# Sliding-window attention in a two-layer decoder: the reciprocals of the softmax sums, one per tick instead of two

**Profile.** One profiled execution on the slowest core, in us unless ns is written; L12 is line 12 of the kernel. 1 busy time (PEld: TensorE's weight loads), 2 busy tenths in 40 slices (PEclk: granted clock), 3 DMA queues, 4 the chain that ended last, 5 costly groups with the idle time before them and its releaser, 6 DMA issues. The chain is left out here.

```text
span 992.8 us, 19508 instructions
## 1 busy us (share of the span) xinstructions
PE 936.3 (94%) x6591; PEld 778.6 (78%) x6607; DVE 797.6 (80%) x1561; ACT 708.6 (71%) x1970; POOL 359.0 (36%) x323
## 2 busy tenths in 40 slices
PE   8889999999999999999989988889999989999998
PEld 4678888888988988888978866667778789875554
DVE  5999987888888787787857989889999754477885
ACT  5778877878778788777742347598999735448882
POOL 2243333433334333443300120266655310007882
PEclk9999999999999999999999997999999999999999
DMA  7423100000000000201215000000000000008762
GB/s 213 119 67 86 39 24 25 23 23 23 25 23 24 24 23 24 82 23 45 66 21 138 1 1 1 1 2 2 2 3 2 2 2 1 1 27 285 236 223 86
DMA packets 61603, 50.42 MB, mean 51 GB/s; under 512 B 18112, under 2 KB 53056, under 8 KB 61504
## 3 DMA queue, kind: packets, MB, share of 16 engines
q1 hardware_dynamic: 61504, 49.17, 16.8%
HBM read 36.74 MB, written 2.23 MB: 39 GB/s over the span
## 5 line engine op out<-in xcount | busy, mean ns | idle before, releaser
L387 POOL TENSOR_TENSOR roped_q<-roped_q,sin_q 128x512 f32<-128x512 f32 x64 | 81.8, 1279 | 261.8 <-DVE sin_q L569 261.8
L454 ACT ACTIVATE P<-banks,neg_max 128x128 f32<-128x128 f32 x256 | 90.5, 368 | 29.9 <-DVE neg_max L585 29.4
L387 POOL TENSOR_TENSOR roped_k<-roped_k,sin_k 128x512 f32<-128x512 f32 x64 | 83.0, 1297 | 47.6 <-DVE sin_k L569 47.6
L1809 ACT ACTIVATE win_P<-banks,win_neg_max 128x128 f32<-128x128 f32 x256 | 91.2, 382 | 4.9 <-DVE win_neg_max L1896 3.6
L462 ACT ACTIVATE oT_hi<-banks,bv_col 128x512 fp32r<-128x512 f32 x64 | 43.9, 687 | 62.4 <-PE banks L776 60.7
L1742 POOL TENSOR_TENSOR win_P<-win_P,win_inv 128x512 f32<-128x512 f32 x64 | 66.5, 1040 | 53.4 <-DVE win_inv L1901 53.3
L480 ACT ACTIVATE sin_q<-banks 64x512 f32<-64x512 f32 x128 | 76.0, 593 | 3.3 <-PE banks L37 1.1
L480 ACT ACTIVATE sin_k<-banks 64x512 f32<-64x512 f32 x128 | 75.9, 593 | 3.1 <-PE banks L37 0.8
L731 PE MATMUL banks<-WO_lo,oT_hi 128*128 128x256 f32 x256 | 73.3, 286 | 2.3 <-DVE oT_lo L589 2.3
L746 PE MATMUL banks<-roped_k,roped_q 128*128 128x128 f32 x512 | 68.3, 276 | 7.1 <-ACT banks L445 6.9
L568 DVE SCALAR_TENSOR_TENSOR roped_k<-banks,qk_bias,cos 128x512 f32<-128x512 f32 x64 | 48.0, 750 | 30.8 <-ACT sin_k L480 30.5
(11 more groups left out here) (440 smaller groups left out, 3093.6 us busy)
## 6 DMA issues: line engine op xcount, KB each, us to landing
PT<-blocks SPq DMA_DIRECT2D x620, 16.0 KB, 1.8
ret_V<-moe_gate_rows SPq DMA_DIRECT2D x16, 512.0 KB, 5.0
ctx<-moe_gate_rows SPq DMA_DIRECT2D x16, 512.0 KB, 5.2
X<-in_x SPq DMA_DIRECT2D x4, 512.0 KB, 6.9
stage<-in_wqT SPq DMA_DIRECT2D x4, 512.0 KB, 4.1
stage<-in_wvT SPq DMA_DIRECT2D x4, 512.0 KB, 6.5
stage<-in_woT SPq DMA_DIRECT2D x4, 512.0 KB, 5.1
ctx<-in_ctxT SPq DMA_DIRECT2D x4, 512.0 KB, 4.2
```

The lines of the kernel that those rows point to most:

```text
L387: nc.gpsimd.tensor_tensor(roped[w][:, p, :], roped[w][:, p, :], sin_part[w][:], ALU.add).then_inc(roped_sum[w], 1)
L454: ins = nc.scalar.activation(P[:, :, i, :], SC[:, i * 128:(i + 1) * 128].rearrange("p (q n) -> p q n", n=Q), ACT.Exp, bias=neg_max[:, u % ...
L1809: ins = nc.scalar.activation(P[:, h % 2, s, i, :], SC[2 * (h % 2) + s][:, i * 128:(i + 1) * 128], ACT.Exp, bias=neg_max[:, h % 2, at:at + ...
```

**Starting point.**

- device time, median of 3 (lowest to highest): 992.02 us (990.56 to 992.89)
- the profiled execution: its own time, and its span: 994.6 us, 992.8 us
- busy over the span: PE / PE weight loads / DVE / ACT / POOL: 936.3 / 778.6 / 797.6 / 708.6 / 359.0 us
- the reciprocals of the changed line: 64 of 128x4, 646.1 to 787.2 us, median 169 ns
- the products by them on POOL: 64 of 128x512, 646.4 to 787.4 us, median 1040 ns

**Task.**

```python
x = x + _L1_attn_ref(_layernorm(x, axis=-1), L1_attn_w_qkv, L1_attn_w_out)

def _L1_attn_ref(x, w_qkv, w_out):          # WINDOW = 64, NUM_HEADS = 16, HEAD_DIM = 16
    ...
    scores = jnp.einsum('bhnid,bhnjd->bhnij', qc, kc) * scale
    ...
    scores = jnp.where(mask[None, None], scores, jnp.finfo(scores.dtype).min)
    probs = jax.nn.softmax(scores, axis=-1)
    out = jnp.einsum('bhnij,bhnjd->bhnid', probs, vc)
    ...
```

**Modification.** VectorE made two reciprocals per tick, of 128x4 each: that of half 0 at the head of its iteration, and that of half 1 behind the maxima of the next tick and a copy. Now it makes one of 128x8, where that of half 1 stood, and it waits there for the exponentials of both halves. The semaphore counts one per tick, and GpSimd's two products of a tick both wait for it. Nothing else is changed: the products, the transposes and their order stay.

```diff
@@ GpSimd @@
                 for h in range(TICKS):
                     for s in range(2):
-                        pool.wait_ge(inv_ready, 2 * h + s + 1)
+                        pool.wait_ge(inv_ready, h + 1)
                         some = P[:, h % 2, s]
                         nc.gpsimd.tensor_tensor(some, some, inv[:, h % 2, 4 * s:4 * s + 4].rearrange("p (h n) -> p h n", n=1).broadcast_to([128, 4, 128]),
                                                 ALU.mult).then_inc(probs_ready, 1)
@@ VectorE @@
-                def invert(h, s):
-                    dve.wait_ge(exps_done, 2 * h + s + 1)
-                    nc.vector.reciprocal(inv[:, h % 2, 4 * s:4 * s + 4], exp_sum[:, h % 2, 4 * s:4 * s + 4]).then_inc(inv_ready, 1)
+                def invert(h):
+                    dve.wait_ge(exps_done, 2 * h + 2)
+                    nc.vector.reciprocal(inv[:, h % 2, :], exp_sum[:, h % 2, :]).then_inc(inv_ready, 1)
 
@@ VectorE's iteration @@
                 for h in range(TICKS + 7):
                     m, p = h // 4, h % 4
-                    if 0 <= h - 1 < TICKS:
-                        invert(h - 1, 0)
                     if 0 <= h - 3 < TICKS:
                         take_PT(h - 3, 1)
                     if p == 1 and 0 < m < PAIRS + CROSS - 1:
@@
                     if 0 <= h - 2 < TICKS:
                         take_PT(h - 2, 0)
                     if 0 <= h - 1 < TICKS:
-                        invert(h - 1, 1)
+                        invert(h - 1)
```

**Forecast.** No engine alone was taken to bound the ticks: DVE paces the first half about as much as PE, and PE is nearly full in the second. 992.0 less 2 gives 990.0 us, range 987.5 to 992.6.

**Outcome.** Run time went up by 0.85%.

The kernel after takes 1000.91 us (median of 5, 1000.31 to 1002.71), against 992.02 us before; the ratio is 1.0085, with a 95% interval of 1.0074 to 1.0096. That is some 9 us slower (8.9 between the medians, 8.4 by the ratio), where 2 us faster was forecast.

A forecast was written before the change was run, and what follows sets the result against it.

The forecast's parts named there:

- About 2 us gained, as DVE sets the pace in some 14 ticks: VectorE's list in the ticks: one reciprocal fewer saves 0.15 us in each of some 14 ticks, nothing in the other 18.
- The products of half 0 have 1.2 us left before TensorE wants them; no new wait on PE: Tick 16: the later first product ends at 723.99 us, PE takes the first transposes at 725.18; no new PE wait expected.
- POOL's bunched work should still fit: GpSimd in the ticks: filled 12.59 of 17 us at its fullest, so its bunched products should still fit.
- The counter-case: Ticks where POOL also scatters and rounds: products later than transposes, 0.3 us lost in each of 10; about 994 us; slower 0.11.

**Why the prediction was wrong.**

**The main cause.** The change was forecast to save 2 us and cost some 9. With both products of a tick waiting for the second reciprocal, GpSimd runs them back to back, 2.04 us, behind it. VectorE's list has a normalisation of SBUF data there in one tick of four, and small sums of the layer norms in four ticks, and these are held up by GpSimd's products. The copy of the transposed probabilities and the maxima of the next tick come behind them, and TensorE and ScalarE wait for those: TensorE's matmuls for the copies 11.5 us instead of 5.6, ScalarE for the maxima 8.2 us instead of 3.6. Pairing the products alone, with every instruction of VectorE in its old place, gave the whole loss (1001.64 us, ratio 1.0088, against 1.0085 for the change). Putting the held up instructions ahead of the reciprocal in the changed kernel took it from 1000.9 to 988.0 us. The same move took the kernel before from 993.0 to 989.2 us, since some of these instructions were held up there too; measured beside it, the changed kernel with the move took 988.75 us. So with the move in both, the changed kernel takes 0.4 us less than the other in place of 9 us more.

**The books.** The normalisation's 16 instructions went from about 0.63 to 0.885 us each, 4 us in all, and the sums of lines 51 and 53 from 1.6 to 4.9 us, 3.3 in all; together 7.4 us. Between the maxima of the first and of the last tick the kernel before took 138.41 us and the changed one 145.56, 7.15 us more. The intervals between the starts of these maxima, worked out from the two timelines, show where. Ticks are counted from 0, and the interval of a tick is the one that ends as its maxima start. The table has the nine in which the changed kernel is over 0.6 us longer, each with a held up instruction, and five ordinary ones:

```
maxima of tick            3     4     9    17    19    22    23    27    31 |   12    13    14    24    25
before, us             4.52  5.30  5.33  5.32  4.33  4.46  4.36  4.32  4.16 | 4.42  4.65  4.07  4.43  4.65
after, us              5.80  6.08  6.03  6.03  5.07  5.29  5.09  5.07  4.79 | 4.42  4.65  4.07  4.41  4.66
what was held up       sum  norm.   sum   sum norm.   sum norm. norm. norm. |    -     -     -     -     -
```

The nine differences sum to 7.15 us. Those of the other intervals cancel: tick 1 takes 2.06 us instead of 2.88, as VectorE does not wait at its head for exponentials any more, and others give that back, among them 0.2 us in each of the ticks 7, 11 and 15, where the normalisation was held up by scatters before and is held up longer now. The rest of the loss, 1.3 to 1.8 us, is not placed for certain. The two profiled spans differ by 8.0 us, and 1.1 us of that arises near 907 us, far behind the ticks, where the profiled execution of the changed kernel has 3.4 us of half clock and that of the kernel before has none.

**"About 2 us gained, as DVE sets the pace in some 14 ticks."** Wrong. The ordinary ticks of the table are equal to 0.02 us without the early reciprocal. A DVE that was busy 16.30 of 17 us (from 700 to 717 us) did not set these ticks. In the five ordinary ones of the kernel before TensorE was idle for 0.00 to 0.31 us, ScalarE for 0.03 to 0.47 and VectorE for 0.17 to 0.74; in ticks 13, 14 and 25 TensorE had the least idle time, in 12 and 24 ScalarE. With the held up instructions moved, the kernel with two reciprocals took 989.18 us and that with one 988.75 us. The term was sized at 2 us and measures 0.4 us, with intervals of the ratios that cover each other. What did come off VectorE is real (64 reciprocals of 170 ns became 32 of 193 ns, and its waits for exponentials fell from 5.6 to 1.3 us), but it was spent in other waits: its copies wait 7.7 us for the transposes instead of 3.2.

**"The products of half 0 have 1.2 us left before TensorE wants them; no new wait on PE."** The first half was right: in tick 16, for which it was worked out, the first product of the changed kernel ends at 727.31 us and the transposes start at 728.49, 1.18 us later, and in no tick is there less than 0.24 us. The weight loads of the transposes wait 0.8 us for the products, against 1.0 before. The second half does not follow from it. PE's matmuls waited 11.5 us for VectorE's copies instead of 5.6.

**"POOL's bunched work should still fit."** It fits in GpSimd's own time, and this was the step that failed: it put the cost of bunching the products at nothing. It looked only at who waits for the product, and not at what runs beside it; there 7.4 us were lost on VectorE. The rows to see it were in the trace of the kernel before: the same normalisation, 128x256 twice, takes 0.73 us at 763.16, where a product of GpSimd has just ended, and 1.56 us at 690.77, where scatters of GpSimd run.

```profile
689.76 1.04 POOL L1742 TENSOR_TENSOR win_P<-win_P,win_inv 128x512 f32<-128x512 f32 x1 [1.09 <-DVE win_inv L1901]
...
690.76 0.61 POOL L1237 TENSOR_TENSOR win_spread<-sp_hot,sp_delta 128x256 f32<-128x256 f32 x1
690.77 1.56 DVE L1873 TENSOR_SCALAR win_xn<-X,mean,rstd 128x256 f32<-128x256 f32 x2
...
691.46 0.73 POOL L1240 TENSOR_TENSOR X<-X,win_spread 128x256 f32<-128x256 f32 x1
```

**The counter-case, 994 us by products that come later than the transposes.** It had the right sign, by luck: its mechanism is not there, as nothing of TensorE waits longer for the products, and its 2 us are less than a quarter of the loss.

**How VectorE is held up.** In the changed kernel a small sum starts during GpSimd's products and ends as they end (682.23 + 2.04 = 684.27, 683.37 + 0.92 = 684.29), and a sum of the same shape behind them takes 0.15 us:

```profile
682.23 2.04 POOL L1742 TENSOR_TENSOR win_P<-win_P,win_inv 128x512 f32<-128x512 f32 x2 [3.14 <-DVE win_inv L1901]
...
683.37 0.92 DVE L51 TENSOR_TENSOR ln_tmp<-stats 128x4 f32<-128x4 f32 x1
...
684.28 0.15 DVE L53 TENSOR_TENSOR ln_tmp<-stats 128x4 f32<-128x4 f32 x1
```

So it is stopped until the product is done, and not slowed in proportion. In the kernel after, operations of DVE that read PSUM beside the products are not touched (the subtraction into win_oT_lo 0.68 us in both kernels, the copies 681 and 686 ns in the mean), nor is the statistics instruction, which reads one SBUF tensor (0.70 us for two beside a product, 0.72 before). The Trainium skill, "SBUF — State Buffer", section "Who interferes with whom", says that VectorE and GpSimd share one pair of SBUF ports under an exclusive lock. By it, a VectorE instruction with two SBUF inputs contends with a GpSimd instruction that reads SBUF, and one with at most one SBUF input does so only in a mode that uses two ports, which tensor_scalar can enter. The traces agree for the sums, which have two SBUF inputs, and for the statistics. For the normalisation, which is a tensor_scalar, they do not settle it. They give no mode of an instruction, and undisturbed the two of a pair start 0.32 us apart for 256 columns, where a copy of 512 out of PSUM takes 0.60 us to the next start, so no doubled rate shows. That the products hold the normalisation up is measured; that it is by the port stays an inference.

**A part that stays open.** In the profiled executions TensorE's granted clock was at half (1.2 GHz in place of 2.4) for 3.4 us in one place of the stage in the kernel before (from 673 to 677 us) and in two in the changed one (from 654 to 658 and from 675 to 678 us). Each time TensorE had just waited 1.2 to 1.7 us for a copy of VectorE. In the kernels with all the moves the clock stayed full from 646 to 700 us. In the tick it falls into it can cost a microsecond: tick 8 took 5.72 us before and 5.68 after, at half clock for 3.4 us in both, and 4.42 with the moves. It is the same in both in that tick, so it is not the loss there. But some of the 0.78 us of tick 4 may be the stretch from 654 us, which the kernel before does not have: with only the normalisation moved, tick 4 still has that stretch and takes 5.72 us, and with all the moves it takes 5.34 at full clock. About 1.3 us of what the moves gained over the kernel before comes with the clock. No run separated these, so the clock is a part of the loss that may come to some 1.5 us (0.4 in tick 4 and 1.1 near 907 us), as an estimate from these profiles. The median of five executions need not have the same share.

**What to carry to other kernels.**

When a change moves work in time on GpSimd, look at what VectorE has in its list beside the new place, and not only at who waits for the result: here 7 us were lost on instructions that the diff does not touch. Where the duration of an instruction at one shape ranges widely in the trace of the kernel before (402 to 891 ns for the normalisation), look whether it is being held up. The cure here was to place it in the list ahead of the semaphore that starts the other engine, which took 12.9 us off the changed kernel and 3.8 us off the kernel before. A short instruction that goes from an engine that is 90% busy is worth something only if the ticks it goes from wait for that engine.

**What the runs showed of the hardware that was not expected.**

- A VectorE sum of 128x4 beside GpSimd's products of 128x512 took 0.92 us instead of 0.15, and one of 128x8 took 1.01 instead of 0.16. In these cases the tiny operation ended within 0.03 us of the large one beside it.
- The tensor_scalar of 128x256 f32 from SBUF to SBUF took 407 ns undisturbed and up to 1.2 us beside a pair of products. GpSimd's products themselves stayed at 1.04 us in the median in every kernel.
- The normalisation and, in four ticks, the small sums with their statistics moved ahead in VectorE's list, with the same work, took the kernel before from 993.0 to 989.2 us.
